# Scores of two heads issued as one step on both halves of TensorE's rows, with a new placing of all stamps

## The diff under test

Scores of a chunk's two heads become one step, which waits for both heads' banks and then alternates between the two halves of the rows. Steps of the softmax and of the turns get a stamp for each head of a pair, at the chunk's period in place of the head's. The buffers for exponentiated heads become four. The set-up of the ternary weights becomes six steps (the load, three for the bias row that was made in the same place, the sums and their total, the rounding; the load moves from one step on the DMA queue to another). All stamps are other numbers, on another scale; the order in which the stages of the groups follow and overlap stays as it was.

```diff
-HEADS_AHEAD = 3
+HEADS_AHEAD = 4
...
+IN_PAIRS = [step + side for step in ("max", "exp", "inverse", "share", "T", "T_in") for side in "01"]
...
 CHUNK = (
-    ((1, 0, ((54.2, "next_context"),)), (C1, 7.873, ((-9.2, "Q"), (-8.77, "K"), (2.15, "query"), (3.41, "key"),
-      (12.29, "O"), (22.95, "attended"), (23.63, "W"), (23.75, "attn_chunk"),)), (H, 3.949, ((-2.72, "S"),
-      (4.96, "T"), (7.74, "max"), (9.54, "exp"), (10.9, "inverse"), (17.08, "T_in"), (151.37, "share"),)),),
...
+    ((1, 0, ((7.26, "next_context"),)), (C1, 6.795, ((-90.15, "attn_chunk"), (-1.97, "K"), (-1.81, "Q"),
+      (-0.64, "key"), (0.61, "query"), (1.94, "max0"), (2.36, "max1"), (2.87, "S"), (4.03, "exp0"), (4.35, "exp1"),
+      (6.14, "inverse0"), (6.56, "inverse1"), (7.54, "T_in0"), (7.7, "share0"), (7.84, "T0"), (8.14, "T1"),
+      (9.05, "share1"), (10.1, "T_in1"), (11.11, "attended"), (11.3, "O"), (13.32, "W"),)),),
...
+    def named(step, k):
+        return (step[:-1], 2 * k + int(step[-1])) if step in IN_PAIRS else (step, k)
...
         def b_units(s, k=0):
-            if s in ("V", "Q", "K", "S", "T"):
+            if s in ("V", "Q", "K", "T"):
                 return [(s, k)]
+            if s == "S":
+                return [("S", 2 * k), ("S", 2 * k + 1)]
...
                     round_load(1)
+                    context(0)
+                elif s == "load_ffn":
                     sp.dma_start(ffn_at, ffn_weights).then_inc(f_in, 16)
-                    context(0)
...
-                if s == "ffn_ternary":
+                if s == "bias_rows":
                     pe.wait_ge(bo1_made, 1)
                     mm(bank[7][:, 0:P], ones[:, :], bo1_d[:, :], start=True, stop=True).then_inc(bo1_made, 1)
-
+                elif s == "f_total":
...
                 elif kind == "S":
-                    h = c
-                    c, half = h // 2, of(h % 2, D1)
                     pe.wait_ge(b_q.sem, b_q.at(g, c + 1))
                     pe.wait_ge(b_k.sem, b_k.at(g, c + 1))
+                    for side in range(2):
+                        free("second", g, "S", 2 * c + side)
                     for j in range(GB):
-                        last = mm(dst[:, of(j)], q1T[c % 2][half, of(j)], k1T[c % 2][half, of(j)], start=True, stop=True)
-                    b_scored.on(last)
+                        for side in range(2):
+                            half = of(side, D1)
+                            last = mm(bank_b(g, "S", 2 * c + side)[:, of(j)], q1T[c % 2][half, of(j)], k1T[c % 2][half, of(j)],
+                                      start=True, stop=True)
+                            if j == GB - 1:
+                                b_scored.on(last)
...
-            def ternary():
+            def bias():
                 dve.wait_ge(gate_made, 1)
...
+            def bias_in():
...
+            def sums():
                 dve.wait_ge(f_in, 16)
...
+            def ternary():
                 dve.wait_ge(f_total, 1)
```

More of the change, by code:

```diff
@@ L85 @@
 ROUNDS = (C1 + NCH) // CPR
-ROUND = ((1, 0, ((-386.12, "first_rounds"), (-176.88, "w_low"), (-33.87, "w_high"), (150.41, "ffn_ternary"),
-         (197.05, "load_downs"),)), (ROUNDS, 12.501, ((-99.36, "keep"), (-1.04, "high"), (17.29, "low"),)),)
+IN_PAIRS = [step + side for step in ("max", "exp", "inverse", "share", "T", "T_in") for side in "01"]
+ROUND = ((1, 0, ((-368.12, "first_rounds"), (7.21, "w_low"), (10.5, "w_high"), (15.65, "load_ffn"), (31.53, "bias"),
+         (34.56, "bias_rows"), (77.13, "bias_in"), (79.29, "f_sums"), (214.07, "f_total"), (258.77, "ternary"),
+         (1086.43, "load_downs"),)), (ROUNDS, 4.549, ((-0.4, "keep"), (5.88, "high"), (7.4, "low"),)),)
@@ L91 @@
 QUERY = (
[L92 to L107, removed]
+    ((1, 0, ((15203.95, "kv"), (15224.46, "x_root"), (15249.99, "x_stats"), (15276.55, "k_bias"),
+      (15319.08, "x_norm"), (15329.49, "k_go"), (15342, "x_turn"), (15345.12, "q_go"), (15355.88, "k_come"),
+      (15369.31, "q_come"), (15371.86, "k_split"), (15374.38, "x_copy"), (15381.71, "q"), (17091.71, "hide"),
+      (17098.21, "v_out"), (69593.01, "q_split"), (69650.64, "q_bias"),)),),
@@ new lines @@
+    ((1, 0, ((-901.49, "kv"), (-160.42, "k_bias"), (-69.85, "x_stats"), (-59.54, "hide"), (-58.19, "x_norm"),
+      (151.63, "x_root"), (242.37, "k_go"), (293.16, "v_out"), (294.42, "x_turn"), (304.26, "q"), (309.87, "k_split"),
+      (341.69, "q_split"), (381.56, "k_come"), (381.95, "q_go"), (805.25, "x_copy"), (1202.92, "q_come"),
+      (2549.75, "q_bias"),)),),
+    ((1, 0, ((-540.27, "kv"), (-508.1, "x_stats"), (-419.73, "x_root"), (-72.71, "v_out"), (-63.96, "k_bias"),
+      (10.56, "k_go"), (11.93, "q_go"), (13.26, "x_norm"), (14.55, "k_come"), (19.81, "k_split"), (25.09, "x_turn"),
+      (28.16, "x_copy"), (35.7, "q"), (36.17, "q_bias"), (39.3, "hide"), (42.3, "q_split"), (44.67, "q_come"),)),),
@@ L108 @@
+    ((1, 0, ((-411.1, "q_go"), (-222.65, "k_go"), (-196.78, "k_come"), (-194.35, "q_come"), (-121.7, "x_root"),
+      (-117.18, "kv"), (-89.92, "k_bias"), (-12.41, "x_stats"), (-12.13, "v_out"), (3.85, "x_turn"), (4.21, "x_norm"),
+      (19.14, "x_copy"), (21.66, "q"), (27.11, "k_split"), (30.05, "q_bias"), (42.89, "q_split"), (44.81, "hide"),)),),
 )
 ATTEND = (
-    ((UNITS0, 5.997, ((-31.9, "S"), (-12.1, "T"), (-9, "exp"), (4.22, "max"), (8.2, "inverse"), (8.79, "O"),
-      (12.21, "product"), (16.49, "T_in"), (17.73, "weigh"),)), (1, 0, ((-38.57, "next_inputs"),
-      (345.69, "next_gp"),)),),
@@ L113 @@
[L113 to L121, removed]
+    ((UNITS0, 3.555, ((-646.39, "weigh"), (-6.27, "S"), (-3.16, "max"), (0.18, "exp"), (2.88, "inverse"),
+      (4.15, "product"), (4.69, "T"), (7.65, "T_in"), (11.47, "O"),)), (1, 0, ((-16.77, "next_inputs"),
+      (110.75, "next_gp"),)),),
@@ new lines @@
+    ((UNITS0, 3.638, ((-0.96, "max"), (0.41, "S"), (0.72, "exp"), (2.37, "inverse"), (5.25, "product"), (8.43, "T"),
+      (8.9, "weigh"), (10.2, "T_in"), (13.98, "O"),)), (1, 0, ((212.84, "next_inputs"), (356.37, "next_gp"),)),),
+    ((UNITS0, 3.866, ((-3.04, "exp"), (-2.42, "S"), (-1.86, "max"), (1.96, "inverse"), (4.04, "product"),
+      (6.35, "T_in"), (6.6, "T"), (8.97, "weigh"), (14.29, "O"),)), (1, 0, ((-428.78, "next_inputs"),
+      (5.2, "next_gp"),)),),
+    ((UNITS0, 3.924, ((-0.41, "max"), (-0.28, "S"), (0.35, "exp"), (3.33, "inverse"), (7.02, "product"), (10.27, "T"),
+      (11.08, "T_in"), (14.57, "O"), (15.26, "weigh"),)), (1, 0, ((28.74, "next_inputs"), (280.54, "next_gp"),)),),
@@ L122 @@
 )
 FFN = (
[L124 to L135, removed]
+    ((PARTS, 10.959, ((-606.57, "gather"), (-404.35, "q_copy"), (-353.89, "q_root"), (-325.8, "wo"),
+      (-136.71, "q_turn"), (-99.75, "wo_out"), (-87.39, "q_stats"), (-40, "quantise"),)), (GB, 7.628, ((7.28, "tanh"),
+      (9.33, "up"), (10, "gated"), (12.61, "requant"), (26.99, "h_turn"), (28.48, "h_copy"), (30.21, "down"),
+      (31.34, "out"),)),),
@@ new lines @@
+    ((PARTS, 18.667, ((-453.69, "gather"), (-18.1, "wo"), (-14.15, "wo_out"), (-11.69, "q_stats"), (-5.24, "q_root"),
+      (1.76, "quantise"), (6.51, "q_turn"), (7.3, "q_copy"),)), (GB, 7.957, ((9.55, "up"), (11.88, "tanh"),
+      (14.77, "gated"), (17.95, "requant"), (22.21, "h_turn"), (25.98, "h_copy"), (27.83, "down"), (30.24, "out"),)),),
+    ((PARTS, 4.928, ((-56.86, "gather"), (-20.2, "wo"), (-8.19, "wo_out"), (-5.9, "q_root"), (-3.88, "q_stats"),
+      (6.97, "quantise"), (8.69, "q_turn"), (13.71, "q_copy"),)), (GB, 8.542, ((10.44, "up"), (14.88, "tanh"),
+      (15.43, "gated"), (19.25, "requant"), (27.54, "h_turn"), (30.27, "down"), (32.15, "h_copy"), (34.29, "out"),)),),
@@ L136 @@
+    ((PARTS, 2.564, ((-238.03, "wo"), (-57.57, "gather"), (-52.06, "wo_out"), (-15.14, "q_stats"), (-13.71, "q_root"),
+      (1.9, "quantise"), (5.67, "q_copy"), (8.06, "q_turn"),)), (GB, 7.431, ((9.96, "up"), (11.79, "gated"),
+      (12.58, "tanh"), (16.93, "requant"), (24.87, "h_turn"), (28.11, "h_copy"), (28.96, "out"), (31.54, "down"),)),),
 )
 CONTEXT = (
-    ((1, 0, ((-34.15, "c_low"), (-30.21, "c_high"),)), (PARTS, 7.41, ((-70.56, "n1_root"), (-44.5, "n2_root"),
-      (-21.7, "n1"), (-1.92, "n2"), (32.69, "n3"), (127.63, "t_high"), (128.11, "t_low"), (151.53, "t_turn"),)), (2 *
-      GB, 4.567, ((-7.75, "V"), (7.82, "v_in"),)),),
@@ L141 @@
[L141 to L146, removed]
@@ L147 @@
-    ((1, 0, ((-122.45, "c_high"), (-97.92, "c_low"),)), (PARTS, 14.239, ((-69.03, "n1_root"), (-61.69, "n2_root"),
-      (-28.47, "n1"), (51.61, "n2"), (89.56, "t_turn"), (104.72, "n3"), (126.79, "t_low"), (143.27, "t_high"),)), (2 *
-      GB, 3.643, ((-10.35, "V"), (52.78, "v_in"),)),),
+    ((1, 0, ((-1780.46, "c_high"), (-231.22, "c_low"),)), (PARTS, 7.78, ((-30.23, "n1"), (-19.27, "n2"),
+      (-14.5, "n1_root"), (-6.36, "n2_root"), (-3.59, "n3"), (4.4, "t_high"), (5.18, "t_turn"), (34.33, "t_low"),)),
+      (2 * GB, 3.22, ((-20.07, "V"), (-17.24, "v_in"),)),),
@@ new lines @@
```

(97 more changed lines are left out.)

## The program it belongs to

```python
x = x + L0_xattn(layernorm(x), ctx, ctx, gp, mask, ...)   # 16 heads of 8
x = x + L0_ffn(layernorm(x), ...)                         # ternary weights
x = x + L1_xattn(layernorm(x), ctx, ...)                  # 16 heads of 64
x = x + L1_ffn(layernorm(x), ...)                         # 8 experts, top 2

def L1_xattn(x, context, ...):
    xn = layernorm(x, ln_gamma, ln_beta)
    q = (xn @ w_q).reshape(B, SQ, 16, 64)
    k, v = split(context @ w_kv)                          # each B, SK, 16, 64
    scores = einsum('bqhd,bkhd->bhqk', q * 64 ** -0.5, k)
    attn = softmax(scores, axis=-1)
    out = einsum('bhqk,bkhd->bqhd', attn, v).reshape(B, SQ, 1024)
    return (out @ w_out + b_out) * tanh(gate[0])
```

## Where the time went without the edit

| | |
|---|---|
| median of three runs | 734.31 us (732.84 to 734.48) |
| the profiled execution's own time | 733.68 us |
| its span in the trace | 731.9 us |
| TensorE matmuls busy | 608.4 us (83%) |
| weight loads busy (beside the matmuls) | 449.5 us (61%) |
| VectorE busy | 486.3 us (66%) |
| ScalarE busy | 391.3 us (53%) |
| GpSimd busy | 250.6 us (34%) |
| mean granted TensorE clock | 0.862 of full speed |

### One profiled run, no edit

One profiled execution on the slowest core, in us unless ns is written; L12 is line 12 of the kernel. 1 busy time (PEld: TensorE's weight loads), 2 busy tenths in 40 slices (PEclk: granted clock), 3 DMA queues, 4 the chain that ended last, 5 costly groups with the idle time before them and its releaser, 6 DMA issues.

```text
span 731.9 us, 12908 instructions
## 1 busy us (share of the span) xinstructions
PE 608.4 (83%) x4184; PEld 449.5 (61%) x4184; DVE 486.3 (66%) x1267; ACT 391.3 (53%) x1405; POOL 250.6 (34%) x225
## 2 busy tenths in 40 slices
PE   3079726898899689998999689998996899997688
PEld 1045312455678567666777566776785678887577
DVE  5177789977688377977876479866775653443554
ACT  2088505665587446664777176664874446652221
POOL 0055212252222227552222057542223044443065
PEclk9555755567999979999999799998999799999699
DMA  4978693000092325220391042311110033321062
GB/s 141 232 255 252 229 240 80 1 2 0 2 252 81 87 60 129 73 87 1 116 237 39 0 136 74 111 30 44 49 55 1 13 119 106 111 88 43 13 185 77
DMA packets 67953, 70.46 MB, mean 96 GB/s; under 512 B 3632, under 2 KB 50992, under 8 KB 67888
## 3 DMA queue, kind: packets, MB, share of 16 engines
q1 hardware_dynamic: 67600, 68.86, 33.9%
q10 hardware_dynamic: 288, 0.79, 0.4%
HBM read 53.84 MB, written 15.79 MB: 95 GB/s over the span
## 4 chain that ended last, share of the span: by engine, by line
PE 59%; DVE 20%; issue 8%; ACT 6%; DMA 3%; POOL 2%; SPq 1%; DVEq 0%; ACTq 0%; POOLq 0%
PE bank L739 8%; PE bank L657 8%; PE bank L862 7%; PE bank L648 7%; PE bank L650 5%; PE bank L649 5%; PE bank L756 4%; PE bank L766 4%; PE bank L709 3%; PE bank L691 2%; ACT b_p L893 2%; DMA w_slot<-chunks_in_parts 2%; PE bank L686 2%; ACT a_p L893 2%; DVE a_nm L1200 1%
## 5 line engine op out<-in xcount | busy, mean ns | idle before, releaser
L893 ACT ACTIVATE b_p<-bank,b_nm 128x128 f32<-128x128 f32 x256 | 90.9, 367 | 65.2 <-DVE b_nm L1204 64.1
L1030 POOL TENSOR_TENSOR b_p<-b_p,b_sum 128x512 f32<-128x512 f32 x64 | 66.6, 1041 | 165.5 <-DVE b_sum L1178 165.5
L893 ACT ACTIVATE a_p<-bank,a_nm 128x128 f32<-128x128 f32 x256 | 90.9, 370 | 52.0 <-DVE a_nm L1200 49.2
L1051 POOL TENSOR_TENSOR work<-work 128x512 f32<-128x512 f32 x64 | 81.8, 1291 | 60.4 <-DMA work<-combine_rows 49.7
L1036 POOL TENSOR_TENSOR a_p<-a_p,a_sum 128x512 f32<-128x512 f32 x32 | 33.4, 1043 | 140.6 <-DVE a_sum L1178 140.6
L739 PE MATMUL bank<-qk 64*128 64x128 f32 x512 | 75.6, 289 | 4.4 <-ACT b_p L893 2.4
L648 PE MATMUL bank<-b_t_hi,w_slot 128*128 128x512 f32 x160 | 75.2, 470 | 4.5 <-DVE work L1377 2.0
L739 PEld LDWEIGHTS bank<-qk 64*128 64x128 f32 x512 | 63.2, 191 | 18.1 <-issue 11.0
L862 PE MATMUL bank<-downs,work 128*128 128x128 f32 x512 | 70.0, 281 | 3.0 <-POOL work L1051 3.0
L1377 DVE SCALAR_TENSOR_TENSOR work<-work,bank 128x512 f32<-128x512 f32 x64 | 43.8, 684 | 42.0 <-PE bank L862 23.3
L862 PEld LDWEIGHTS bank<-downs,work 128*128 128x128 f32 x512 | 63.9, 191 | 10.8 <-POOL work L1051 4.0
(11 more groups left out here) (191 smaller groups left out, 1252.6 us busy)
## 6 DMA issues: line engine op xcount, KB each, us to landing
w_slot<-chunks_in_parts SPq DMA_DIRECT2D x96, 256.0 KB, 5.6
work<-combine_rows SPq DMA_DIRECT2D x32, 256.0 KB, 5.4
chunks_in_parts<-w_slot SPq DMA_DIRECT2D x8, 768.0 KB, 4.3
k_st<-k_stacked SPq DMA_DIRECT2D x8, 512.0 KB, 7.1
q_st<-q_stacked SPq DMA_DIRECT2D x8, 512.0 KB, 8.1
k_stacked<-k SPq DMA_DIRECT2D x8, 384.0 KB, 2.9
q_stacked<-q SPq DMA_DIRECT2D x8, 384.0 KB, 3.3
qk<-chunks_dram SPq DMA_DIRECT2D x8, 384.0 KB, 5.0
```

Of the source, the lines that this page charges most:

```text
L893: last = nc.scalar.activation(p[:, n, :], src[:, of(n)], ACT.Exp, bias=nm[:, n:n + 1], accum_out=total[:, n:n + 1])
L1030: b_shared.on(nc.gpsimd.tensor_tensor(p[:, :, :], p[:, :, :], spread(b_sum[:, h % 4, :], P), ALU.mult))
L1051: b_mixed.on(nc.gpsimd.tensor_tensor(hf[n % 4], hf[n % 4], c_b[e % 2], ALU.mult))
```

## Expected

The prediction took TensorE to bound the kernel where the second layer attends. From 734.3 us it subtracted 21 for the overlapped scores and 1 for the ternary set-up, giving 712 us, 8 in 10 between 697 and 735.

## Timing with the edit

Run time went down by 1.1%.

The changed kernel takes 724.44 us (median, 722.77 to 726.63), the kernel before 733.58 us in the same runs: a ratio of 0.9885, with a 95% interval of 0.986 to 0.9911. That is about 9 us less, where 22 were forecast. The profiled execution spans 724.8 us, 7.1 less than before.

The account below looks back on a forecast made before the run.

Parts of the forecast that it names:

- Halves of rows overlap as halves of columns do, 40.6 us of TensorE's work: Second layer's score products: alternating row halves overlap like the attention product's column halves, removing 40.6 us of TensorE's work.
- The way to the other side: Score weight loads don't overlap, their 63.2 us stay, pairs wait for banks: about 742 us; 0.14 for any slower outcome.
- At most 31 us of it lie on the path: Score line's 8% of the 731.9 us span, 58.6 us, falls to about 27, so 31 us at most.
- A pair needs two of three banks, and a third of the gain goes back for that: Banks shared by scores, turned heads, queries and keys: waiting for two returns a third, leaving some 21 us.
- 1 us for the ternary set-up in six steps: In the start, splitting a stretch of about 8 us of VectorE, where TensorE is not full, gains 1 us.
- Nothing for the new stamps: Order of stages kept; some microseconds possible either way, counted as nothing in the sum but included in the range.

## Afterwards

### Why the prediction had the overlap right and the time wrong

The main cause of the outcome: the pairing halved TensorE's time for the scores, from 75.6 to 37.9 us, but in groups 0 to 2, whose chunk stages (the second layer's attention, chunk by chunk) hold three quarters of it, the pairs' own round then set the pace: from a pair's scores through both softmaxes, GpSimd's product of exponentials and inverse sums, and the turns (transpositions) of both heads to the next scores. Five such rounds of group 2 at the full clock took 35.92 us before, with TensorE busy for 35.76, and 34.55 us after, with TensorE busy for 32.94. Rounds with steps of other stages in them grew, up to 11.2 us. The three stages together took 191.7 us and then 195.2, though TensorE's busy time in them fell from 179.9 to 160.8. Group 3 alone turned its share into time, about 10 us; 7 us were gained before the first scores and 6.8 lost outside the chunk stages later. The sum is the 7 us between the two traces; by the medians it is 9.

- *Halves of rows overlap as halves of columns do, 40.6 us of TensorE's work.* Right: 37.7 us went, and the weight loads fell too, from 63.2 to 31.9 us. The way to the other side, loads that don't overlap, did not come about.
- *At most 31 us of it lie on the path, by the score line's 8% of the chain of waits, because TensorE bounds the kernel there.* This is the step that failed, with the one after it. TensorE did bound these stages before, but the chain names whoever was last to be ready and doesn't say how close the next was. With most of the product with the output weights left out in six of eight chunks, 18.9 us less of TensorE's work, the kernel gained about 4.5 us, with an interval from nothing to 9, and the five rounds, four of them with that cut, took 34.60 us in place of 34.55. With GpSimd's product on 8 of 128 columns, TensorE's work unchanged, it gained 17 us; in the traces 13.7 of 17.8 us lie in the chunk stages of groups 0 to 2, some of it perhaps the granted clock's, and none in that of group 3. The same cut took 3.4 us from the kernel before. So in groups 0 to 2 the bound moved from TensorE to the softmax's round, and the change, pairs and new stamps together, moved it; the pairs on the old stamps were not tried.
- *A pair needs two of three banks, and a third of the gain goes back for that.* The cost was seen, its size was a guess. In groups 0 to 2 all of the gain went back: 28.3 us less of score work there (three quarters of 37.7) left the three stages 3.5 us longer. TensorE's waits for GpSimd's product rose from 4.0 to 13.8 us, and those of the query product for a bank that the exponential reads from none to 10.3 us. The Trainium skill (TensorEngine Tiling (Array Packing), PSUM Pressure) states that row tiling increases the pressure on PSUM, since different row tiles write to different banks; the 10.3 us are in line with it, though not all of them hang on the banks alone: with four products on one half and then four on the other, which hold the same banks, they were 3.9 us. With the turn of the second head put behind the next scores, the waits for that bank grew to 25.3 us and the kernel to 737.9 us, so the banks hold the round as well as the product does; how much each holds alone stays open.
- *1 us for the ternary set-up in six steps.* With the six put back into one place the kernel took 725.25 us beside 724.44: no difference.
- *Nothing for the new stamps (the numbers that order all steps), either way.* Not settled: 7.0 us gained before the first scores and 6.8 us lost later are read from the traces, the granted clock differs in them, and what the stamps do inside the rounds was not tested apart from the pairs.

With the overlap undone in part (four products on one half of the rows, then four on the other), so that 21.1 us of TensorE's time came back, the kernel took 0.8% more, 5.6 us with an interval of about 2 to 9. In the undisturbed rounds of group 2 the pair's scores grew by 0.55 us and the round by 0.51. TensorE's work and the pairs' round are thus close to each other there: more work on TensorE costs nearly its full size, less of it saves nothing.

### What to carry to other kernels

Before pricing a cut on the busiest engine, follow one round of the loop through all engines and compare its length with that engine's work: the cut pays down to that length and no further. A chain of waits that names one engine says who was last, not by how much. Putting two units of work into one step puts their later steps into one round and doubles the buffers held at once, so it wants either other work in between, as group 3 had, or perhaps more buffers, which was not tried here.

### What the runs showed of the hardware

- Four products on one half of the rows followed by four on the other still overlapped in part: the score line was busy for 59.0 us, between the 75.6 us of separate steps and the 37.9 us of products in alternation.
- GpSimd's product of exponentials and inverse sums took 1043 ns on 128 x 512 elements and 242 ns on 128 x 32: a sixteenth of the elements took about a quarter of the time.
- The granted clock in the start differed between traces with little effect. From 40 to 85 us it was 0.64 in the changed kernel's trace and 0.92 in that of the kernel with most of the product with the output weights left out, and the first scores came at 179.0 and 177.3 us.
